# Rotary turn by shifted partitions, one strided store per head, and units taken batch by batch

## What was changed

The columns of the folded q and k weights are stored with the four heads innermost, so that a projected tile has partition 4d + h for element d of head h, and the two halves of every head lie 64 partitions apart. The second projection and `wr` are gone: VectorE multiplies the one projected tile by the cosines, and by the sines in two instructions of 64 partitions each that write to the other half. ScalarE makes the high part twice, the low rest is written over the rotated rows, and the three lie side by side in one room, from which one DMA a head fills all 96 rows. The first two low rests are VectorE's, all others GpSimd's. Units go batch by batch and no longer alternate between batches. All copies of values and the copies of sums are ScalarE's; sums and weighted sums have two buffers. The reciprocals are in eight pieces on VectorE, as before. The last unit has no scores of its own left beside it, and starts the output projection at share 0.04 and not 0.40; five and not four beats of it lie beside the unit. The shared expert's weights are split two tiles later.

```diff
+        def folded(part, j):
+            at = wq[:, part, j * D:(j + 1) * D]
+            return at if j == 2 else at.rearrange("p (g d h) -> p g d h", d=DK, h=HPG)
+
+        def fold_of(j):
+            return pw[j][:, :] if j == 2 else pw[j][:, :].rearrange("p (g h d) -> p g d h", d=DK, h=HPG)
...
-                for r in range(2):
-                    for j in range(2):
-                        pool.wait_ge((wqh_ok, wql_ok)[r], j + 1)
-                        src = wq[:, r, j * D:(j + 1) * D].bitcast(F32).rearrange("p (a d) -> p a d", d=DK)
-                        dst = wr[:, r, j * D:(j + 1) * D].rearrange("p (a d) -> p a d", d=DK)
-                        for k in range(2):
-                            pool.tensor_copy(dst[:, :, k * HF:(k + 1) * HF], src[:, :, (1 - k) * HF:(2 - k) * HF]
-                                             ).then_inc(wr_ok, 1)
-                pool.wait_ge(wr_ok, 8)
+                pool.wait_ge(rstd_ok, GT)
...
-                    act.activation(wq[:, 0, j * D:(j + 1) * D], pw[j][:, :], ACT.Copy).then_inc(wqh_ok, 1)
+                    act.activation(folded(0, j), fold_of(j), ACT.Copy).then_inc(wqh_ok, 1)
...
-        pvs = sb("pvs", [P, QB], F32)
-        sums = sb("sums", [P, QB], F32)
-        rc, rn, hi = keep["rc"], keep["rn"], keep["hi"]
-        lo = sb("lo", [P, 2, QB], F32R)
+        pvs = sb("pvs", [P, 2, QB], F32)
+        sums = sb("sums", [P, 2, QB], F32)
+
+
+        rot = [keep["turned"], sb("rot", [P, 3, QB], F32)[:, :, :]]
...
-        wh, wl = ([q3t[:, 0, r, c, :] for c in range(DC)] for r in range(2))
+        wh, wl = ([rs[:, r, c * D:(c + 1) * D] for c in range(DC)] for r in range(2))
...
-        FIRST_SPLIT = 10
+        FIRST_SPLIT = TILES - 4
+        LO_DVE = 2
...
-        BEATS = 4
+        BEATS = 5
...
-            out = spread(n, scores_of(0, 0), 0.02, 0.30) + [(0.36, ("maxima", n, 0))]
+
             if n + 1 == UNITS:
-                out += [(0.0, ("out_load", n, 0))] + [(0.12 + 0.06 * c, ("out_w", n, c)) for c in range(DC)]
+                out = [(0.01 + 0.02 * c, ("out_w", n, c)) for c in range(DC)]
                 for k, i in enumerate(range(-3, BEATS)):
                     own = beat(i)
-                    out += [(0.40 + 0.085 * (k + j / len(own)), step) for j, step in enumerate(own)]
+                    out += [(0.04 + 0.115 * (k + j / len(own)), step) for j, step in enumerate(own)]
                 return sorted(out, key=lambda step: step[0])
...
-            for p, (start, split) in enumerate(((0.0, 0.1), (0.12, 0.22), (0.35, 0.45), (0.55, 0.65))):
+            last = n + 2 == UNITS
+            out = spread(n, scores_of(0, 0), 0.02, 0.27) + [(0.33, ("maxima", n, 0))]
+            for p, (start, split) in enumerate(((0.0, 0.1), (0.10, 0.20), (0.25, 0.35), (0.45, 0.55))):
                 out += [(start, ("proj", n + 1, p)), (split, ("split", n + 1, p))]
-                out += [(split + 0.02 * (h + 1), ("top", n + 1, (p, h))) for h in range(HPG)]
-            out += spread(n + 1, scores_of(1, 0), 0.42, 0.66) + spread(n + 1, scores_of(1, 1), 0.66, 0.88)
-            out += [(0.885, ("combine", n + 1, 0)), (0.92, ("maxima", n + 1, 1))]
+            ends = (0.35, 0.60, 0.88) if not last else (0.30, 0.52, 0.74)
+            out += spread(n + 1, scores_of(1, 0), *ends[0:2]) + spread(n + 1, scores_of(1, 1), *ends[1:3])
+            out += [(ends[2] + 0.005, ("combine", n + 1, 0)), (ends[2] + 0.04, ("maxima", n + 1, 1))]
+            if last:
+                out += spread(n + 1, scores_of(0, 0), 0.78, 0.94) + [(0.97, ("maxima", n + 1, 0))]
+                out += [(0.80, ("out_load", n, 0))]
...
-            out, value = [("proj", 0, 0), ("proj", 0, 1)], iter(range(TILES))
-            for p in range(PROJ):
-                out.append(("split", 0, p))
-                out += [("top", 0, (p, h)) for h in range(HPG)]
-                out += [("value", 0, next(value)) for _ in range(V_DVE // PROJ)]
-                if p + 2 < PROJ:
-                    out.append(("proj", 0, p + 2))
+            value = iter(range(TILES))
+            out = [("proj", 0, 0), ("proj", 0, 1), ("split", 0, 0)]
+            out += [("value", 0, next(value)) for _ in range(2)]
+            out += [("proj", 0, 2), ("split", 0, 1), ("proj", 0, 3)]
+            out += [("value", 0, next(value)) for _ in range(2)]
+            out += [("split", 0, 2)]
+            out += [("value", 0, next(value)) for _ in range(2)]
+            out += [("split", 0, 3)]
             out += [("value", 0, next(value)) for _ in range(2)]
             for i, piece in enumerate(scores_of(1, 0) + scores_of(1, 1)):
                 out.append(("score", 0, piece))
-                if i % 8 == 5:
+                if i % 5 == 4:
...
-        every = [(b, g) for g in range(GROUPS) for b in range(BATCH)]
-        plan = opening()
+        every = [(b, g) for b in range(BATCH) for g in range(GROUPS)]
...
+        def room_of(n, p):
+
+            room = rot[(place["proj", n, p] - 1) % 2]
+            low = (2, 1)[halves[p][0]]
+            return room[:, 0, :], room[:, 3 - low, :], room[:, low, :]
...
-                def stack(n, b, p):
-                    j, k = halves[p]
-
-                    def send(src, row):
-                        rows = slice(row * DK, (row + 1) * DK)
-                        for h in range(HPG):
-                            dst = q3t[rows, b, k, h, :] if j == 0 else k3t[rows, b, h, k * QB:(k + 1) * QB]
-                            sp.dma_start(dst.bitcast(F32), src[h * DK:(h + 1) * DK, p % 2, :].bitcast(F32)
-                                         ).then_inc(stacked[j][k][b], 16)
-
-                    sp.wait_ge(hi_ok, place["split", n, p])
-                    send(hi, 1 if j == 0 else 2)
-                    sp.wait_ge(lo_ok, place["split", n, p])
-                    send(lo, 2 if j == 0 else 1)
-
                 def step(kind, what, n, b, g):
                     if kind == "split":
-                        stack(n, b, what)
+                        (j, k), u = halves[what], n % 2
+                        src = rot[(place["proj", n, what] - 1) % 2]
+                        lo_done(sp, n, what)
+                        sp.wait_ge(hi_ok, 2 * place[kind, n, what])
+                        for h in range(HPG):
+
+                            dst = q3t[0:KS, u, k, h, :] if j == 0 else k3t[0:KS, u, h, k * QB:(k + 1) * QB]
+                            sp.dma_start(dst.bitcast(F32), src[h:P:HPG, :, :]).then_inc(stacked[what][u], 16)
...
-                        p, u = what, what % 2
-                        pool.wait_ge(rotated, 2 * place[kind, n, p])
-                        pool.tensor_tensor(rc[:, u, :], rc[:, u, :], rn[:, u, :], ALU.add).then_inc(roped, 1)
-                    elif kind == "split":
-                        p, u = what, what % 2
-                        pool.wait_ge(hi_ok, place[kind, n, p])
-                        sent = before(n, p)
-                        if sent:
-                            pool.wait_ge(*sent)
-                        pool.tensor_tensor(lo[:, u, :], rc[:, u, :], hi[:, u, :].bitcast(F32), ALU.subtract
-                                           ).then_inc(lo_ok, 1)
+                        sines, _, rows = room_of(n, what)
+                        pool.wait_ge(rotated, 3 * place[kind, n, what])
+                        pool.tensor_tensor(rows, rows, sines, ALU.add).then_inc(roped, 1)
+                    elif kind == "split" and place[kind, n, what] > LO_DVE:
+                        high, _, rows = room_of(n, what)
+                        pool.wait_ge(hi_ok, 2 * place[kind, n, what])
+                        pool.tensor_tensor(rows.bitcast(F32R), rows, high, ALU.subtract).then_inc(lo_ok, 1)
...
-                    for i, w in enumerate((wq, wr)):
-                        free(("proj", n, p), i)
-                        products(pe, ring_bank(("proj", n, p), i)[:, :],
-                                 [(w[:, 0, cols], rs[:, 0, at]), (w[:, 0, cols], rs[:, 1, at]),
-                                  (w[:, 1, cols], rs[:, 0, at])]).then_inc(turned, 1)
+                    free(("proj", n, p))
+                    products(pe, ring_bank(("proj", n, p))[:, :],
+                             [(wq[:, 0, cols], rs[:, 0, at]), (wq[:, 0, cols], rs[:, 1, at]),
+                              (wq[:, 1, cols], rs[:, 0, at])]).then_inc(turned, 1)
...
-                        p, u = what, what % 2
-                        act.wait_ge(roped, place["proj", n, p])
-                        sent = before(n, p)
-                        if sent:
-                            act.wait_ge(*sent)
-                        act.activation(hi[:, u, :], rc[:, u, :], ACT.Copy).then_inc(hi_ok, 1)
-                    elif kind == "top":
-                        p, h = what
-                        j, k = halves[p]
-                        dst = q3t[0:DK, b, k, h, :] if j == 0 else k3t[0:DK, b, h, k * QB:(k + 1) * QB]
```

(155 more changed lines are left out.)

37 lines of the change are left out of this document (15 added, 22 removed).

## The program it belongs to

```python
def _rope(x):
    rot = concatenate([-x[..., half:], x[..., :half]], axis=-1)   # half = 16 of 32
    return x * cos + rot * sin
qkv = (x @ W_qkv.T + b_qkv).reshape(B, S, 16, 3 * 32)
q, k, v = split(qkv, 3, axis=-1); q = _rope(q); k = _rope(k)
attn = softmax(where(causal, -10000.0, einsum('bihk,bjhk->bijh', q, k) * scale), axis=2)
out = einsum('bijh,bjhk->bihk', attn, v).reshape(B, S, D) @ W_out.T + b_out
```

## Where the time went without the edit

| what | value |
|---|---|
| median time | 1222.66 us |
| profiled execution, time / span | 1222.47 / 1220.4 us |
| TensorE matmul busy | 1155.3 us (95%) |
| VectorE busy | 603.6 us (49%) |
| ScalarE busy | 533.9 us (44%) |
| GpSimd busy | 380.0 us (31%) |
| moved by DMA | 95.38 MB |

### One profiled run, no edit

How to read it: one execution, slowest core, us unless ns; L and a number is a source line. 1 busy time by engine, 2 the same in 40 slices (tenths; PEclk the granted TensorE clock), 3 DMA queues, 4 the chain that set the end, 5 groups by cost and what they waited for, 6 DMA issues and landing times.

```text
span 1220.4 us, 19756 instructions
## 1 busy us (share of the span) xinstructions
PE 1155.3 (95%) x6136; PEld 817.1 (67%) x6136; DVE 603.6 (49%) x1322; ACT 533.9 (44%) x969; POOL 380.0 (31%) x376
## 2 busy tenths in 40 slices
PE   5788999999999999998999999999999999999995
PEld 4554544444445445776788888888888888888883
DVE  4586777787777772554763464222332224222221
ACT  4357676676776765342212353222422224222221
POOL 7222333333333311211077113232232233232221
PEclk9899999999999999998999999999999999999998
DMA  5022121121211211422143668333353233333332
GB/s 166 18 70 53 27 62 35 36 52 40 49 45 27 62 45 44 173 105 78 53 143 84 212 220 276 57 57 67 76 138 66 53 57 66 53 61 62 53 61 27
DMA packets 53260, 95.38 MB, mean 78 GB/s; under 512 B 11080, under 2 KB 11336, under 8 KB 53016
## 3 DMA queue, kind: packets, MB, share of 16 engines
q1 hardware_dynamic: 36696, 60.78, 16.1%
q0 software_dynamic: 14144, 28.99, 13.3%
q10 hardware_dynamic: 2304, 4.20, 1.3%
HBM read 49.62 MB, written 27.37 MB: 63 GB/s over the span
## 4 chain that ended last, share of the span: by engine, by line
PE 51%; DVE 1%; DMA 0%; ACT 0%; issue 0%; POOL 0%; ACTq 0%; POOLq 0%; DVEq 0%
PE e_ps_g L46 16%; PE e_ps_u L46 15%; PE e_ps_y L46 15%; PE e_ps_h L1631 3%; PE e_ps_x L1594 2%; DMA out<-shared,e_pairs 0%; POOL out L1555 0%; DVE e_hs L1736 0%; ACT L1290 0%; DVE r_eqt L1317 0%; DVE r_gts L1319 0%; DVE r_eq L1316 0%; DVE r_gt L1315 0%; DVE r_rank L1320 0%; DVE e_xl L1708 0%
## 5 line engine op out<-in xcount | busy, mean ns | idle before, releaser
L1555 POOL DMA_INDIRECT out<-shared,e_pairs x54 | 86.8, 1608 | 336.9 <-ACT shared L1652 308.4
L46 PE MATMUL e_ps_g<-W,e_xh 128*128 (+1 forms) x560 | 180.9, 404 | 2.3 <-DVE e_xl L1708 2.3
L46 PE MATMUL e_ps_y<-W,e_hh 128*128 (+1 forms) x560 | 178.3, 399 | 1.8 <-DVE e_hl L1744 1.8
L46 PE MATMUL e_ps_u<-W,e_xh 128*128 (+1 forms) x560 | 172.5, 389 | 0.0
L1736 DVE TENSOR_TENSOR e_hs<-e_ps_u,e_sg 128x512 f32<-128x512 f32 x70 | 48.4, 691 | 230.9 <-PE e_ps_u L46 230.7
L938 PEld LDWEIGHTS b_sc_t<-W 97*128 97x128 f32 x384 | 69.0, 190 | 138.1 <-ACT b_e L1056 74.2
L938 PE MATMUL b_sc_t<-W 97*128 97x512 f32 (+3 forms) x384 | 146.6, 408 | 7.9 <-ACT b_e L1056 5.8
L1056 ACT ACTIVATE b_e<-b_sc_t 128x512 f32<-128x512 f32 (+3 forms) x256 | 120.1, 485 | 76.4 <-PE b_sc_t L938 73.6
L1121 DVE CUSTOM_DVE_ANT_0 b_ring<-b_ring,mask_q 128x128 f32<-128x128 f32 (+3 forms) x256 | 118.8, 516 | 34.1 <-PE b_ring L918 33.3
L46 PEld LDWEIGHTS e_ps_u<-W,e_xh 128*128 128x128 f32 x560 | 105.1, 188 | 22.0 <-issue 0.3
L918 PE MATMUL b_ring<-W 96*128 96x512 f32 (+3 forms) x384 | 114.2, 354 | 2.0 <-DVE b_mx L1118 0.9
(11 more groups left out here) (210 smaller groups left out, 1826.4 us busy)
## 6 DMA issues: line engine op xcount, KB each, us to landing
shared<-in_w SPq DMA_DIRECT2D x14, 1024.0 KB, 7.0
W<-W SPq DMA_DIRECT2D x128, 64.0 KB, 2.0
W<-b_lo SPq DMA_DIRECT2D x128, 64.0 KB, 2.0
out<-shared SPq DMA_DIRECT2D x32, 256.0 KB, 3.0
shared<-in_wg SPq DMA_DIRECT2D x7, 1024.0 KB, 8.3
xn<-shared SPq DMA_DIRECT2D x16, 256.0 KB, 2.1
shared<-out ACTq DMA_DIRECT2D x16, 256.0 KB, 3.2
shared<-in_qkv_w SPq DMA_DIRECT2D x12, 256.0 KB, 3.7
```

Of the source, the lines that this page charges most:

```text
L46: last = pe.matmul(out, l, r, start=(i == 0), stop=(i == len(terms) - 1))
L1555: pool.indirect_dma_start(out=t["out"], out_offset=bass.IndirectOffsetOnAxis(ap=pairs[:, a.at, 0:1], axis=0), in_=y[:, a.u, :], in_offset= ...
```

## Measured

Slower: a run takes 4.0% more time than it did.

The changed kernel took 1271.59 us (median of four runs, 1269.98 to 1271.77) against 1223.51 us for the kernel before in the same comparison (1217.88 to 1225.05): ratio 1.0402, 95% interval 1.0371 to 1.0432. It is 48 us slower. The profiled executions have spans of 1269.9 and 1220.4 us.

A forecast was written before the change was run, and what follows sets the result against it. TensorE was taken to bound attention, though not purely. Gains of 27 us (products), 7 us (stalls), 3 us (GpSimd) and 3 us (last unit), less about 4 us, made 36 us: 1187 us, range 1162 to 1210.

The forecast's parts named there:

- 34 us in the units: Attention units: 27 us from removed TensorE products over eight projections of units, 7 us from fewer stalls for exponentials.
- 4 us are lost to VectorE and the longer store: Attention stage: the extra VectorE work and the longer store give back about 4 us of the gain.
- Removed work: Each attention unit: 12 turned-weight products removed, 3.4 us of TensorE; ScalarE loses 6 us.
- the 4.4 us that were forecast: Gain per attention unit: 3.4 us of removed TensorE products and about 1 us from fewer stalls for exponentials.
- The strongest rival of the prediction: Attention: VectorE's longer rotation chain delays score maxima, TensorE waits 5 us more a unit than saved; 1260 us, slower 0.05.
- the net 1.3 us of VectorE a unit: Attention unit: half-used products add 2.7 us, two copies given up save 1.4 us; net 1.3 us on 37 us.
- The last part: Last unit: output projections start earlier, filling the gap of 2.7 us and little else; 3 us gained.
- The opening: Ahead of the attention stage: GpSimd's turning of weights is removed, a guessed gain of 3 us.

## Review

### Why the prediction was wrong

The main cause of the measured loss of 48 us is the new timetable, not the new rotation. In the list of steps the next unit's scores were moved from share 0.42 to 0.35 of a unit, and the projections that feed them by less, so that TensorE came to the scores ahead of the moment at which their stacked rows had landed. With the old timetable put back in the six ordinary units alone (all but the last two), the changed kernel took 1233.5 us and not 1271.6 us. The kernel before with nothing but the new timetable took 1256.3 us and not 1222.1 us.

**What the prediction said.** TensorE bounds attention; without the second projection, and with ScalarE relieved, it gives back 34 us in the units; 4 us are lost to VectorE and the longer store; 1187 us in all, with 0.88 for faster.

**Removed work: removed as said, but not paid out.** ScalarE lost 6.4 us a unit for the 6 us said, and TensorE the 12 products a unit. But with the old timetable back a unit took 48.0 us for 49.2 us before: 1.2 us of the 4.4 us that were forecast. With one sine product in place of two besides, it took 45.4 us, 3.8 us less than before. So the gain was there, and two other costs covered it.

**The timetable: the step that failed.** The prediction summed work by engine and had no term for the new places of the scores; it never set them against the chain that feeds them (rotation, copies, subtraction, store). In one unit of the changed kernel this chain took 12.7 us from the end of the second projection to the landing, and TensorE came to the first score after 9.5 us. With the old timetable back it came there after 11.2 us, and the chain took about 10.9 us. The list of steps counts from start to start: the gap is 0.25 of a unit, 12 us at 48 us a unit, for 0.30, 14 us, before. The strongest rival of the prediction had the time about right (1260 us, with 0.05), but named the longer chain of the new rotation and a hold on score maxima. That is not what happened: the kernel before, with the old rotation and the new timetable, had 12.7 us from the projection to the score too. The reserve could have been read in the trace of the kernel before: the rows landed by estimate 2.2 us ahead of the first score, and the new places took away 2.5 us.

**VectorE: the term that was mis-sized.** The prediction took the net 1.3 us of VectorE a unit (1.8 us measured with the old timetable back) as covered, because 38 us is under a unit of 48, and gave VectorE and the store 4 us together. With one sine product in place of two (the swap of the halves left out) and the old timetable, the kernel took 1210.4 us and not 1233.5 us: 23 us for 22 us of VectorE work. TensorE's next scores need banks that VectorE has read; its waits for the sine products fell from 7.9 to 2.0 us in the six units. So VectorE's work in order counted in full here, though its busy share of the six units was only 83% (238.2 of 288.2 us). That the sum comes out one for one is in part chance: the opening gave 5 us of the 23 us for less than 3 us of work. The timetable is worth nearly the same with either: 38 us with two sine products, 34 us with one.

**The clock added to the price.** The six units lost 29.5 us in the changed kernel. Waits for the store and for the sine products make 25.2 us, where before about 8 us of other waits stood. The granted clock was 0.91 of 324.9 us against 0.98 of 295.4 us, that is 0.09 x 324.9 = 29 against 0.02 x 295.4 = 6 us of lost clock; part of it falls into the waits, so the two do not add up. After one wait of 3.3 us it was at half for about 10 us. The Trainium skill says, in "TensorE: Matmul & The Clock Gate", section "HAM oscillation — how this bites in real kernels", that a wait for a DMA can leave the work behind it at half rate, in every round again. The trace of the changed kernel agrees in the main: each of the six units has stretches at half clock, of 3 to 10 us. The kernel before with the new timetable agrees less: six waits of 17.0 us in all left the clock at 0.97.

**The last part.** 3 us of gain were said for the last unit and its output projections. They gained 4.7 us, but unit 6, which took over scores, lost 10.5 us, with one wait of 3.7 us for the store. The part behind the output projection took 8.2 us more. With the split of the shared expert's weights back in its place (and the old timetable) this part was 9.7 us shorter than with the timetable alone, the part ahead of it 4.0 us longer, and the median 3.6 us lower, which is within the intervals of the two runs. So the later split explains the longer last part, but little of the total.

**The opening.** 3 us of gain were guessed, for the weights that GpSimd no longer turns; 6.0 us were lost. In the trace TensorE waits there 10.1 us for ScalarE's copies of values, which stand behind its splits, and VectorE 9.9 us for stores that free its two rooms. That cause is argued from the waits, and was not run alone. The second sine product has a part in it: the opening took 94.0 and 96.1 us in the two runs with one, and 99.0 to 100.4 us in the changed kernel and the three runs with two.

Not told apart: unit 6's 10.5 us between its wait and its added scores, and the order batch by batch, which no run undid. With the old timetable back the changed kernel is still 11 us slower than the kernel before; VectorE's added work, unit 6 and the later split are what the runs show of it.

### What to carry to other kernels

Where a static plan sets the order on every engine, a change of places is a change of its own: read in the trace how long before its use a result lands, and compare this reserve with what the new plan takes away, before work is added up. The Trainium skill ("DMA: Bandwidth & Descriptors", section "Rules for kernel authors") says to issue a DMA early and to wait for it late. Here the scores that wait for the store were moved 0.07 of a unit earlier, and TensorE stood 15.1 us in six units. An engine at 83% that hands banks back in order can be the one that bounds; work added to it cost its full length here. Give new rotation and new timetable a run each.

### What the runs showed of the hardware

Two VectorE products of 64 partitions that write to the other half of the partitions took 0.689 us each, as long as one of 128 partitions that stays in place (0.691 us for the cosines), so the split by halves doubled VectorE's time. A product of 64 partitions that stays in place was not run, so what the write to the other half costs by itself is not told apart. Around and behind three waits of TensorE of 3.3 us the clock was at half for about 10, 10 and 7 us. In the kernel before with the new timetable, waits of 2.6 to 3.6 us, 17.0 us in all, had stretches at half clock of 0 to 7 us with them and left the clock of the six units at 0.97, so the same length of wait did not always bring a long drop.
